# Eight one-scalar compares in place of one broadcast compare, for the destination one-hots of a graph network's gather stages

## The chip, the cores and the metric

One core of a Trainium2 chip runs the whole program. The metric is the device time of one execution in microseconds (us). The engines are named as the profile names them: PE (TensorE), DVE (VectorE), ACT (ScalarE), POOL (GpSimd) and SP (SyncE, here only a queue for transfers).

## What is computed

A stack of four graph layers over 6250 nodes with 128 features and 106250 edges that are sorted by their destination. Each layer ends in a layer norm over x plus the layer's result:

```python
msgs = edge_weight[:, None] * x[src]                       # layer 0
h = relu(segment_sum(msgs, dst) @ W0.T + b)
h = segment_sum((x @ W1)[src] * norm, dst)                 # layer 1, twice, with W1 and W2
h_EV = concat([h_E, x[src], x[dst]])                       # layer 2
h = relu(relu(h_EV @ W1 + b1) @ W2 + b2) @ W3 + b3
dh = segment_sum(h, dst) / count                           # then norm, a 128-512-128 MLP, norm
h1 = segment_sum(x[dst], src) / degree                     # layer 3 (weighted)
out = concat([x, h1]) @ W
```

## The kernel before

The edges are padded and cut into 832 chunks of 128, an edge to a partition. As the destinations are sorted, all edges of a chunk fall into a window of 128 nodes that begins at the chunk's first destination. A segment sum is therefore a product on PE: the 128 gathered rows of a chunk times a 128x128 one-hot matrix O, whose row e has its one where `iota` equals `dloc[e]`, the destination of edge e counted from the window's start. The product is a piece of 128 columns that DVE adds into the accumulator `acc` at the window's place.

Chunks go in halves of eight (`HALF = 8`): 52 iterations (`ITERATIONS`) with the halves b = 0 and 1, each half with buffers of its own: `G[b]` for the gathered rows, `O[b]` for the one-hots, `IX[b]` for the indices. Four gather stages run like this, one after the other: k = 0 (rows of the input, weighted), 1 and 2 (rows of `table`, the two convolutions), and the edge stage, here called stage 3 (rows of `table_p`). Between them lie short dense stages in groups of seven blocks. The last part of the program scatters (L506) and makes no such one-hots.

POOL issues the gathers. `gather_half` (L443) waits for the half's indices in `IX[b]` (written by ACT, L524) and for the buffer `G[b]` to be free (the sums of the same half one iteration earlier; in the edge stage the first product L1235), and then issues eight indirect DMAs, one a chunk. Each takes one column of `IX[b]` as its 128 indices and brings 128 rows of 512 B. The transfer lands later and raises `gathered[k][b]`.

PE waits for the one-hot (`onehot[k][b]`) and for the gathered rows and makes the eight products of a half (L1162). DVE waits for them (`summed`), adds them one after the other (L816; in stage 0 also a row of counts, L820; in stage 2 also three operations a batch, L832, L836 and L838, that look for repeats), and then makes the one-hots of the same half for the next iteration: `make_onehot`, L799. So eight chunks' one-hots are one tensor_tensor over 1024 elements per partition: `iota` repeated along the chunks against the half's eight columns of `dloc`, each repeated along its chunk. Both inputs and the output lie in SBUF. In every gather stage this is done once a half: 104 times (two more in stages 0 to 2, ahead of what is used).

In the edge stage a half is two batches of four chunks (`BATCH = 4`), and DVE's order is written out by hand in `edge_iteration`: adds of an older batch (L985), `spread` (L962, another one-hot, read from PSUM), an add, on every second step `edge_onehot` (L968), then `max_h2` (L976), which PE's window sums (L1253) wait for. `edge_onehot` waits first until the sums that used its buffer are done. `along` and `over` are the two helpers that repeat a tile by a stride of zero; a scalar operand of tensor_scalar is instead one value per partition. The setup makes two 128x128 matrices, L767 and L768, by a tensor_scalar with one scalar per partition.

Of the kernel before, what the change touches and what calls it, by code (L numbers as in the profile page):

```python
# [24 lines left out]
HALF = 8  # L25
# [14 lines left out]
def gnn_program(nc, x, edge_attr_t, first_dst, dst_t, src_t, weight_t, w0_t, w1, w2, e_w1, e_w2, e_w3,  # L40
                e_wd1, e_wd2, w_last, row_vectors, e_b1, e_b2, e_bd1, out):
    f32, bf16, i32, u32 = mybir.dt.float32, mybir.dt.bfloat16, mybir.dt.int32, mybir.dt.uint32
    ALU = mybir.AluOpType
    ACT = mybir.ActivationFunctionType
    AX = mybir.AxisListType
    ds = bass.ds

    with ExitStack() as ctx:
        def sb(name, shape, dt=f32):
            return ctx.enter_context(nc.sbuf_tensor(name, shape, dt))  # L50

        def sem(name):
            return ctx.enter_context(nc.semaphore(name))
# [19 lines left out]
        dloc = sb("dloc", [P, CHUNKS_AHEAD])  # L73
# [18 lines left out]
        iota = sb("iota", [P, P])  # L92
# [16 lines left out]
        def in_space(at, *shape):  # L109
            n = shape[0] * shape[1]  # L110
            return space[:, at:at + n].rearrange("p (a b) -> p a b", b=shape[1])

        G, Gw, O, Win = ([in_space((2 * n + b) * HALF * P, HALF, P) for b in range(2)] for n in range(4))
# [59 lines left out]
        onehot = [[sem(f"onehot{k}{b}") for b in range(2)] for k in range(3)]  # L173
# [35 lines left out]
        o_made = sem("o_made")  # L209
# [31 lines left out]
        def bank(n, k=1):  # L241

            return ps[:, n:n + k, :].rearrange("p a b -> p (a b)")
# [4 lines left out]
        def along(ap, n=P):  # L248

            return ap.unsqueeze(2).broadcast_to([ap.shape[0], ap.shape[1], n])  # L250

        def over(ap, n):

            return ap.unsqueeze(1).broadcast_to([ap.shape[0], n, ap.shape[1]])
# [7 lines left out]
        def window_starts(eng, kind, c, n):  # L262

            _, starts = nc.values_load_multi_w_load_instructions(
                first[0:1, ds(c, n)], engines=[kind], min_val=0, max_val=NODES - 1,
                skip_runtime_bounds_check_because="destinations are node numbers")
            return list(starts)
# [483 lines left out]
        def _(dve):  # L751
# [32 lines left out]
            for z in range(2):  # L784
                last = nc.vector.tensor_tensor(dloc[:, z * half_c:(z + 1) * half_c],
                                               dloc[:, z * half_c:(z + 1) * half_c],
                                               bank(z)[:, 0:half_c], ALU.subtract)
# [7 lines left out]
            dve.wait_ge(setup_dloc, 2)  # L795
            step(nc.vector.tensor_tensor(vec[:, VB3, :], vec[:, VB3, :], bank(1)[:, 0:P], ALU.add))

            def make_onehot(k, i, b):
                nc.vector.tensor_tensor(O[b], over(iota[:], HALF),  # L799
                                        along(dloc[:, ds(i * 2 * HALF + b * HALF, HALF)]),  # L800
                                        ALU.is_equal).then_inc(onehot[k][b], 1)

            def sums(k):

                per = 2 * (HALF * (2 if k == 0 else 1) + (6 if k == 2 else 0))
                for b in range(2):
                    make_onehot(k, 0, b)
                with dve.Fori(0, ITERATIONS) as i:
                    step.enter(i, per)
                    for b in range(2):  # L810
# [37 lines left out]
                        if k == 0:  # L848
                            step.wait(0)
                        dve.sem_inc(added[k][b], 1)  # L850
                        make_onehot(k, i + 1, b)
                    step.leave(ITERATIONS)

# [111 lines left out]
            def edge_onehot(i, b, t):  # L965
                if not (type(t) is int and t < 4):
                    dve.wait_ge(e_summed, t - 2)
                nc.vector.tensor_tensor(O[b][:], over(iota[:], HALF),  # L968
                                        along(dloc[:, ds(i * 2 * HALF + b * HALF, HALF)]),
                                        ALU.is_equal).then_inc(o_made, 1)  # L970

            def max_h2(t, par):
                dve.wait_ge(h2_product, t + 1)
# [17 lines left out]
            def edge_iteration(i, start, end):  # L991
                for s in range(4):
                    t = i * 4 + s
                    if s == 3:
                        adds = edge_adds(i, 0, t - 3)
                    elif not start:
                        adds = edge_adds(i - 1, s + 1, t - 3)
                    else:
                        adds = iter(())
                    next(adds, None)  # L1000
                    if not (end and s == 3):
                        spread(t + 1, (s + 1) % 2)
                    next(adds, None)
                    if s % 2 == 0:
                        edge_onehot(i, s // 2, t)
                        next(adds, None)
                    if not (start and s == 0):
                        max_h2(t - 1, (s + 1) % 2)
                    for _ in adds:
                        pass  # L1010
# [402 lines left out]
```

## Time and profile before

| | |
|---|---|
| median of three runs | 6757.12 us (6756.76 to 6759.2) |
| span of the profiled execution | 6751.5 us |
| busy: POOL | 4744.5 us, 70% |
| busy: PE | 3966.1 us, 59% |
| busy: DVE | 2822.7 us, 42% |
| busy: ACT | 1023.1 us, 15% |

The span runs from the first to the last instruction of one execution. That execution's own time was not given; the median stands 5.6 us above its span, which is what lies around the program. A duration in the profile is that of one instruction, or the sum where several of one kind follow each other without a pause; consecutive instructions of one engine overlap a little at their ends.

### The profile page before, as it was taken

How to read it: one execution, taken by the hardware profiler on the slowest of the kernel's cores; microseconds unless marked ns; L12 is line 12 of the kernel's file. 1: busy time of each engine (PE TensorE's matmuls, PEld its weight loads, DVE VectorE, ACT ScalarE, POOL GpSimd, SP SyncE). 2: the span in 40 equal slices, each digit the busy share in tenths (PEclk: the TensorE clock that was granted, in tenths of full speed). 3: DMA queues.
4: the chain of work that ended last, by engine and by line, in shares of the span. 5: the costliest groups of instructions: out<-in, count | busy, mean ns of one | idle time of the engine just before them, and what ended most of it. 6: DMA issues, size and time to landing. Idle time of an engine off the chain costs nothing.

```text
span 6751.5 us, 88522 instructions
## 1 busy us (share of the span) xinstructions
PE 3966.1 (59%) x20060; PEld 3249.2 (48%) x20060; DVE 2822.7 (42%) x7164; ACT 1023.1 (15%) x3215; POOL 4744.5 (70%) x4229
## 2 busy tenths in 40 slices
PE   4565556433333344444445888888886666666663
PEld 3444444333333333333334887888754445444453
DVE  4444444233333356666665555555562111111114
ACT  2222222100000000000002111111132222222222
POOL 7777775377777757777773777777417888888882
PEclk8667766556565665556556999999885555555556
DMA  3111111311111111111112455455305555555554
GB/s 83 50 50 49 51 50 39 113 51 51 51 50 51 49 53 47 47 48 49 48 48 73 140 141 142 142 145 142 94 19 75 71 70 74 70 72 71 70 70 104
DMA packets 567518, 491.81 MB, mean 73 GB/s; under 512 B 107258, under 2 KB 492794, under 8 KB 567491
## 3 DMA queue, kind: packets, MB, share of 16 engines
q0 software_dynamic: 226304, 273.32, 21.7%
q1 hardware_dynamic: 329044, 201.77, 10.9%
q10 hardware_dynamic: 12144, 16.42, 0.7%
q8 instruction: 10, 0.16, 0.0%
q14 instruction: 16, 0.13, 0.0%
HBM read 402.90 MB, written 88.22 MB: 73 GB/s over the span
## 4 chain that ended last, share of the span: by engine, by line
DMA 24%; POOL 21%; PE 21%; issue 14%; DVE 2%; ACTq 0%; ACT 0%; SPq 0%; POOLq 0%; DVEq 0%
POOL space L443 14%; DMA sums<-R,RX 13%; DMA space<-table,IX 7%; PE ps L1162 7%; POOL sums L506 7%; PE ps L1234 3%; PE ps L1235 3%; PE ps L1244 2%; DMA space<-table_p,IX 2%; PE ps L1253 2%; PE ps L1233 2%; DMA space<-sums 1%; PE ps L1221 1%; DVE acc L1092 1%; PE ps L1303 1%
## 5 line engine op out<-in xcount | busy, mean ns | idle before, releaser
L443 POOL DMA_INDIRECT space<-table,IX x1664 | 1704.0, 1024 | 622.9 <-issue 522.3
L1162 PE MATMUL ps<-space 128*128 128x128 f32 x4992 | 1155.1, 425 | 1438.6 <-DMA space<-table,IX 986.0
L1162 PEld LDWEIGHTS ps<-space 128*128 128x128 f32 x4992 | 1073.7, 327 | 1547.5 <-DMA space<-table,IX 571.4
L506 POOL DMA_INDIRECT sums<-R,RX x832 | 1286.1, 1546 | 274.5 <-issue 127.4
L816 DVE TENSOR_TENSOR acc<-acc,ps 128x128 f32 x2496 | 715.2, 287 | 1328.1 <-PE ps L1162 1194.8
L443 POOL DMA_INDIRECT space<-table_p,IX x832 | 835.7, 1004 | 338.4 <-issue 268.7
L443 POOL DMA_INDIRECT space<-in_x,IX x832 | 827.9, 995 | 282.9 <-issue 281.7
L1333 PE MATMUL ps<-Mw,ET 128*128 128x129 f32 x1664 | 425.8, 436 | 493.7 <-ACT R L713 493.7
L1079 DVE TENSOR_TENSOR ET<-ps,srcF 128x512 f32<-128x512 f32 x208 | 143.9, 692 | 1180.3 <-PE ps L1333 1180.3
L1333 PEld LDWEIGHTS ps<-Mw,ET 128*128 128x128 f32 x1664 | 370.6, 327 | 548.1 <-issue 548.1
L524 ACT COPY IX<-srcI 128x8 int32 (+1 forms) x424 | 82.2, 195 | 3053.9 <-DMA space<-table,IX 2198.8
L1323 PEld LDWEIGHTS ps<-space,OT 128*128 128x128 f32 x1664 | 368.1, 326 | 176.0 <-issue 174.9
L1323 PE MATMUL ps<-space,OT 128*128 128x128 f32 x1664 | 428.8, 439 | 4.0 <-DMA space<-table_x 4.0
L799 DVE TENSOR_TENSOR space<-iota,dloc 128x1024 f32<-128x1024 f32 x318 | 389.9, 1227 | 87.1 <-DVE acc L816 53.1
L458 POOL TENSOR_TENSOR rstd<-var,minus_half 128x7 f32<-128x7 f32 x42 | 62.2, 1482 | 478.2 <-DVE var L865 478.2
L1149 PE MATMUL ps<-rows,pick_src 3*128 3x512 bf16 x208 | 115.0, 554 | 403.4 <-DVEq L847 401.1
L1234 PE MATMUL ps<-space,EW 128*128 128x128 f32 x1664 | 351.7, 296 | 0.0
L1235 PE MATMUL ps<-OT,space 128*128 128x128 f32 x1664 | 350.6, 296 | 0.0
L1233 PE MATMUL ps<-ident,space 128*128 128x128 f32 x832 | 255.2, 307 | 157.9 <-DMA space<-table_p,IX 116.9
L985 DVE TENSOR_TENSOR acc<-acc,ps 128x128 f32 x832 | 235.1, 283 | 196.0 <-DVE acc L985 118.4
L832 DVE TENSOR_TENSOR H<-ps,srcF 128x512 f32<-128x512 f32 x208 | 143.9, 692 | 395.0 <-PE ps L1162 390.7
L976 DVE TENSOR_TENSOR H<-ps,minus_b 128x512 f32<-128x512 f32 x208 | 143.8, 691 | 377.7 <-PE ps L1244 364.2
(149 smaller groups left out, 5557.0 us busy)
## 6 DMA issues: line engine op xcount, KB each, us to landing
space<-in_edge_attr_t SPq DMA_DIRECT2D x104, 512.0 KB
space<-table_q SPq DMA_DIRECT2D x832, 64.0 KB
space<-table_x SPq DMA_DIRECT2D x832, 64.0 KB
space<-table,IX POOLq DMA_INDIRECT x1664, 2.5
space<-in_x,IX POOLq DMA_INDIRECT x832
space<-table_p,IX POOLq DMA_INDIRECT x832
sums<-R,RX POOLq DMA_INDIRECT x832, 3.4
sums<-zeros ACTq DMA_DIRECT2D x40, 322.5 KB, 5.4
```

The costliest lines, as they stand in the source:

```text
L443: pool.indirect_dma_start(G[b][:, j, :], None, table, bass.IndirectOffsetOnAxis(ap=IX[b][:, j:j + 1].bitcast(u32), axis=0),).then_inc(gath ...
L506: pool.indirect_dma_start(sums_d[j], bass.IndirectOffsetOnAxis(ap=RX[q][:, j:j + 1].bitcast(u32), axis=0), R[q][:, j, :], None, compute_op ...
L799: nc.vector.tensor_tensor(O[b], over(iota[:], HALF), along(dloc[:, ds(i * 2 * HALF + b * HALF, HALF)]), ALU.is_equal).then_inc(onehot[k][b ...
L816: step.go(nc.vector.tensor_tensor(acc[:, ds(starts[j], P)], acc[:, ds(starts[j], P)], bank(2 * b, 2)[:, j * P:(j + 1) * P], ALU.add))
L832: step.go(nc.vector.tensor_tensor(eq[:], blocks_of(bank(4 + q), P, BATCH), along(srcF[:, ds(c + q * BATCH, BATCH)]), ALU.is_equal))
L985: step.go(nc.vector.tensor_tensor(acc[:, ds(n0, P)], acc[:, ds(n0, P)], bank(5 + s % 2)[:, j * P:(j + 1) * P], ALU.add))
L1162: last = mm(bank(2 * b, 2)[:, j * P:(j + 1) * P], rows[:, j, :], O[b][:, j, :], start=True, stop=True)
L1233: mm(to, G[b][:, q * BATCH + j, :], ident[:], start=True, stop=False, is_transpose=True)
L1234: mm(to, EW1[:, 0, :], Gw[b][:, q * BATCH + j, :], start=False, stop=False)
L1235: last = mm(to, Win[b][:, q * BATCH + j, :], OT[par][:, j, :], start=False, stop=True)
L1323: last = mm(bank(2 + par)[:, j * P:(j + 1) * P], OT[par][:, j, :], Win[b][:, q * BATCH + j, :], start=True, stop=True)
L1333: last = mm(bank(4, 2)[:, j * 256:j * 256 + ROW], ET[par][:, j, :], Mw[par][:, j, :], start=True, stop=True)
```

## The change

The one-hots of a half are written by eight tensor_scalar operations, one a chunk, instead of one tensor_tensor. Each compares `iota` (128 elements per partition) with one column of `dloc` as its scalar per partition and writes one chunk of `O[b]`. Only the last of the eight raises the semaphore. What is computed, the buffers, the waits and the order around it are the same.

```diff
+            def window_onehot(i, b):
+                for j in range(HALF):
+                    last = nc.vector.tensor_scalar(O[b][:, j, :], iota[:], dloc[:, ds(i * 2 * HALF + (b * HALF + j), 1)],
+                                                   None, ALU.is_equal)
+                return last
+
             def make_onehot(k, i, b):
-                nc.vector.tensor_tensor(O[b], over(iota[:], HALF),
-                                        along(dloc[:, ds(i * 2 * HALF + b * HALF, HALF)]),
-                                        ALU.is_equal).then_inc(onehot[k][b], 1)
+                window_onehot(i, b).then_inc(onehot[k][b], 1)
...
             def edge_onehot(i, b, t):
                 if not (type(t) is int and t < 4):
                     dve.wait_ge(e_summed, t - 2)
-                nc.vector.tensor_tensor(O[b][:], over(iota[:], HALF),
-                                        along(dloc[:, ds(i * 2 * HALF + b * HALF, HALF)]),
-                                        ALU.is_equal).then_inc(o_made, 1)
+                window_onehot(i, b).then_inc(o_made, 1)
```

## Rows read from the trace of the kernel before

**Rows 1.** Busy times by stretch, one gather stage a line, stages 0 to 3.

```profile
core 0: us, PE busy (x) PEld busy (x) DVE busy (x) ACT busy (x) POOL busy (x), PEclk, DMA share, GB/s
30.00:1124.00 1094.00, 634.29 (x3334) 507.44 (x3335) 486.83 (x1757) 271.92 (x927) 827.75 (x832) 0.73 0.19 51
1279.00:2357.00 1078.00, 385.15 (x1648) 358.99 (x1648) 364.06 (x927) 20.34 (x103) 814.03 (x832) 0.58 0.20 52
2410.00:3567.00 1157.00, 498.44 (x1856) 377.04 (x1854) 711.59 (x1545) 20.33 (x103) 889.87 (x832) 0.57 0.18 48
3679.00:4837.00 1158.00, 996.74 (x7574) 921.21 (x7575) 578.94 (x1323) 149.64 (x308) 835.36 (x832) 0.92 0.50 142
```

**Rows 2.** POOL's gathers in each stage's stretch: busy, mean ns, idle before.

```profile
L443 POOL DMA_INDIRECT space<-in_x,IX x832 | 827.9, 995 | 282.9 <-issue 281.7 <-ACT IX L524 1.2
L443 POOL DMA_INDIRECT space<-table,IX x832 | 814.1, 979 | 302.9 <-issue 256.3 <-ACT IX L524 46.6
L443 POOL DMA_INDIRECT space<-table,IX x832 | 889.9, 1070 | 320.0 <-issue 266.0 <-DMA table<-T 54.0
L443 POOL DMA_INDIRECT space<-table_p,IX x832 | 835.7, 1004 | 338.4 <-issue 268.7 <-PE ps L1235 47.6 <-DMA table_q<-space 16.3
```

**Rows 3.** Timeline of stage 2, POOL and DVE around a one-hot.

```profile
3005.89 0.94 POOL L443 DMA_INDIRECT space<-table,IX  x1 [0.30 <-issue]
...
3006.85 1.23 DVE L799 TENSOR_TENSOR space<-iota,dloc 128x1024 f32<-128x1024 f32 x1 [0.24 <-DVE acc L816]
3007.13 1.76 POOL L443 DMA_INDIRECT space<-table,IX  x1 [0.30 <-issue]
3009.20 0.94 POOL L443 DMA_INDIRECT space<-table,IX  x1 [0.30 <-issue]
```

**Rows 4.** Timeline of stage 2 around L832 and L836.

```profile
3000.39 0.94 POOL L443 DMA_INDIRECT space<-table,IX  x1 [0.30 <-issue]
3000.66 0.69 DVE L832 TENSOR_TENSOR H<-ps,srcF 128x512 f32<-128x512 f32 x1 [3.88 <-PE ps L1162]
...
3001.49 0.69 DVE L836 TENSOR_TENSOR H<-H,lower 128x512 f32<-128x512 f32 x1
3001.64 1.36 POOL L443 DMA_INDIRECT space<-table,IX  x1 [0.30 <-issue]
```

**Rows 5.** Timeline of stage 0, two one-hots in a row.

```profile
44.61 0.94 POOL L443 DMA_INDIRECT space<-in_x,IX  x1 [0.30 <-issue]
...
45.43 2.36 DVE L799 TENSOR_TENSOR space<-iota,dloc 128x1024 f32<-128x1024 f32 x2
45.85 1.62 POOL L443 DMA_INDIRECT space<-in_x,IX  x1 [0.30 <-issue]
```

**Rows 6.** Timeline of the first two gathers of the program, then stage 1's first.

```profile
29.62 1.03 DVE L774 TENSOR_TENSOR V<-srcF,XT 128x832 f32<-128x832 f32 x1
29.86 1.94 POOL L443 DMA_INDIRECT space<-in_x,IX  x1 [17.07 <-issue]
30.68 0.23 DVE L776 TENSOR_SCALAR minus_b<-vec 128x128 f32<-128x128 f32 x1
30.83 0.22 DVE L777 COPY T<-eb 128x128 f32<-128x128 f32 x1
31.08 0.59 DVE L778 CAST dloc<-rowI 128x832 f32<-128x832 int32 x1
31.59 0.59 DVE L779 CAST stage<-first 1x832 f32<-1x832 int32 x1
...
1278.88 1.03 POOL L443 DMA_INDIRECT space<-table,IX  x1 [39.57 <-ACT IX L524]
```

**Rows 7.** Timeline of the end of stage 2's dense part.

```profile
3657.83 5.43 POOL L480 MEMSET acc<- 128x6400 f32 x1
3658.17 6.51 DVE L875 TENSOR_SCALAR T<-A,mv,rstd 128x128 f32<-128x128 f32 x7 [1.85 <-POOL rstd L458]
```

**Rows 8.** Timelines of DVE: tensor_scalar with one and with two scalars.

```profile
12.67 0.27 DVE L767 TENSOR_SCALAR ident<-iota,iop 128x128 f32<-128x128 f32 x1
12.87 0.27 DVE L768 TENSOR_SCALAR lower<-iota,iop 128x128 f32<-128x128 f32 x1
...
1184.43 1.89 DVE L875 TENSOR_SCALAR X<-A,mv,rstd 128x128 f32 x7 [1.71 <-POOL rstd L458]
...
4948.89 2.33 DVE L875 TENSOR_SCALAR B<-ps,mv,rstd 128x128 f32<-128x128 f32 x7 [1.71 <-POOL rstd L458]
```

**Rows 9.** Waits in stage 3's stretch: who waited for whom, us, times, longest.

```profile
DVE H L976 <- PE ps L1244: 359.5, 156, 6.8
PE ps L1233 <- DMA space<-table_p,IX: 116.9, 42, 7.8
POOL space L443 <- PE ps L1235: 47.6, 37, 2.6
```

## Prediction

> **What bounds the kernel now.** I read the busy times stage by stage first. The four gather stages last 1094, 1078, 1157 and 1158 us [rows 1], 4487 of the 6751.5 us, and all one-hots of the change are made there. DVE, the engine that the change touches, is busy for 364 to 712 us of each and PE for 385 to 997, so neither seems full; POOL is busy for 814 to 890. Then POOL's gathers by stage [rows 2]: 832 in each, and the idle time before them is almost all "issue", some 0.30 us before each one [rows 3], which is POOL's own step to the next. Busy and idle time together make 1111, 1117, 1210 and 1174 us, which is the stage with the wait that leads into it. So in stages 0 to 2 POOL runs from the first gather to the last with nothing but its own steps between them, and every ns of a gather is a ns of the kernel. Only in stage 3 does it wait for another engine within the stage: 47.6 us, 37 times, for PE's first product [rows 9].
>
> What matters is then what a gather costs. An undisturbed one takes 0.94 us [rows 3, 4], but the means are 995, 979, 1070 and 1004 ns [rows 2]. Over 944 ns that is 832 x 0.051 = 42 us, 29, 105 and 50: 226 us of stretched gathers. The timeline shows what stretches them. The one-hot of 3006.85 ends at 3008.08. The gather that POOL begins inside it, at 3007.13, takes 1.76 us and ends at 3008.89, 0.82 after the one-hot's end; the next is plain again [rows 3]. L836, the other operation whose two inputs lie both in SBUF, does the same: it ends at 3002.18, and the gather from 3001.64 ends at 3003.00, again 0.82 later. L832 from 3000.66, one of whose inputs is in PSUM, touches nothing, though it overlaps the gather of 3000.39 [rows 4]. So a gather needs something from SBUF at its start (it takes its indices there), gets it only when a tensor_tensor with two SBUF inputs is over, and needs 0.82 us from then on. A gather that began ahead of the tensor_tensor isn't hurt: that of 44.61 still ran when a one-hot began at 45.43, and took 0.94 [rows 5].
>
> Going through the gathers one by one by this mark (the end lies 0.82 us behind the end of a one-hot), 355 of 3328 are stretched by a one-hot: 78, 98, 97 and 82 in the four stages, by 42, 29, 68 and 51 us; rows 3 show one of them. In stage 2 another 141, by 37 us, belong to L836 (one stands in rows 4) and stay. The tensor_tensor one-hots thus cost POOL 42 + 29 + 68 + 51 = 190 us, 0.46 us for each of the 416. It is this sum that the change can win, and nothing of it is seen in DVE's busy time.
>
> **The change part by part.** *DVE.* The one-hot removed takes 1.23 us [rows 3]. Of the eight operations that come, the nearest row is the pair L767, L768: 128 elements against one scalar per partition, 0.27 us each, 0.20 from start to start [rows 8]. A train of eight is 7 x 0.19 + 0.27 = 1.6 us. With two scalars seven take 1.89, so 0.27 a step [rows 8]; that is the upper bound, 7 x 0.27 + 0.34 = 2.2 us. The address of the scalar now changes eight times instead of once, but L875 computes moving addresses too, and is in the bound. I take 1.6 us, as one scalar is what is used: DVE gets 0.4 us more per one-hot, 416 x 0.4 = 166 us in all. What hides it in stages 0 to 2 is that a half takes POOL 10.4 to 11.1 us and DVE 3.5 to 6.9 (364 and 712 us over 104 halves [rows 1]), and that the one-hot is for the iteration after. I cost it at nothing there. Without that cover it would be the 166 us. In stage 3 `max_h2` is queued right behind it on DVE, and PE's window sums wait for that. DVE waited 359.5 us before `max_h2` [rows 9], 156 of 208 times, so in a quarter of the steps it is the late one. If the 0.4 us lands on PE there, that is 52 x 0.4 = 21 us at most, and PE has 116.9 us of waits for gathered rows to take it up [rows 9]. I take nothing and keep 20 us for the range.
>
> The Trainium skill, "VectorE: DVE Perf Modes", section on the TRN2 errata, speaks against the change: each SBUF operation pays a fixed latency, so many small tiles pay it many times, and it asks for tiles of 512 elements or more. The trace agrees, with 0.20 us a step for 128 elements against 1.23 for 1024; but it prices DVE, which isn't what ends last here.
>
> *POOL, what goes.* The 190 us above: in stages 0 to 2 139 us straight off the path, in stage 3 51 us.
>
> *POOL, what comes.* The trace shows no tensor_scalar train beside gathers, so I bound its cost. A tensor_scalar from SBUF isn't read like a tensor_tensor: seven from SBUF take 1.89 us where seven from PSUM take 2.33 [rows 8], so I read it as a faster form, and this form and POOL exclude each other in writing also: the L875 operations issued from 3658.17 on stood until POOL's memset was over at 3663.26 [rows 7] (seven of them took 6.51 us instead of 1.89). What this does to a gather is shown once, in the first of the program [rows 6]. L774, two SBUF inputs, ends at 30.65; by the mark the gather should end at 31.47, and it ends at 31.80. 0.08 of these 0.33 us are that of a first gather, which stage 1's shows (1.03 against 0.94). 0.25 us remain, while the one-input operations L776 to L779 ran from 30.68 to beyond 31.80 with hardly a gap. A gather that was stopped all that time could not have ended before 32. So it touches the shared way rarely after its start: about once. The nearest row for the read at the start is the pair of one-hots: the first ends at 46.66, the second at 47.79, and the gather of 45.85 ends at 47.47, 0.82 behind the first [rows 5]. POOL gets its turn between two operations that follow without a pause.
>
> So the train is a thing with a door every 0.19 us. In 1.6 us of it 1.6 / 1.25 = 1.3 gathers begin, each waits 0.1 us on the mean at its start and once more at the later touch: 1.3 x 2 x 0.1 = 0.26 us per one-hot, against 0.46 now. Bounds: below, 0 (the trace leaves open that the short reads are never met). Above, 1.6 us, everything stopped; between them, by the share seen in the first gather, 0.25 us per 1.1 us, 0.37 per train (0.5 with the whole 0.33). I take 0.26, which the two rows nearest to it support, rows 5 and 6.
>
> *Sum.* Stages 0 to 2: 139 - 312 x 0.26 = 58 us won. Stage 3: 51 - 104 x 0.26 = 24, of which I count half, 12, since POOL already waits there for PE [rows 9] and will wait longer when it is earlier. Together 70 us. Span 6751.5 - 70 = 6681.5; the median lies 5.6 above the span, so 6687 us (6757.1 - 70).
>
> **The rivals.**
>
> *The train doesn't open (slower).* If POOL is let in only when DVE stops, a gather that begins in the train waits for its end. The start falls every 1.25 us, the train is 1.6 long, so one always falls in, and it waits 1.6 - 0.62 = 1.0 us: 416 x (1.0 - 0.46) = 225 us more, 6980. It turns on whether the shared way is handed over between two operations 0.19 us apart; with a mean wait over 0.46 the change loses. For it: two operations of DVE both in the faster form without a pause were never seen to let POOL in, rows 5 are of the other form, and L776 and L777 in rows 6 can be read either way. Against it: rows 5, and that the two casts L778 and L779 followed each other without a pause till 32.18 while the gather ended before.
>
> *The gather is stopped throughout.* 1.6 us per train less what is in the issue gaps, 1.3: 416 x (1.3 - 0.46) = 350 us, 7107; with all 1.6, 7230. This is what the Trainium skill says in "SBUF — State Buffer", "Who interferes with whom": an operation in a two-port mode, which tensor_scalar can enter, and a GpSimd instruction exclude each other for the whole instruction, while a tensor_tensor with two SBUF inputs stops only GpSimd's reads. The last part the trace confirms (rows 3 and 4); for the first, rows 7 agree for a memset, and rows 6 show a loss of 0.25 us only for a gather.
>
> *It evens out.* At the 0.37 us per train of the first gather's share, stages 0 to 2 win 139 - 115 = 24 and stage 3 half of 13: 30 us won, 6727. At 0.5 it is 17 us lost in stages 0 to 2, 6774. Between 0.41 and 0.49 no change can be told.
>
> *Nothing of it is met.* At 0 us: 139 + 25 to 51 won, 6567 to 6593.
>
> **How the numbers follow.** The forecast case, doors and few touches, 6640 to 6735: 0.50. Nothing met: 0.07. Evens out: 0.15. The train doesn't open: 0.23. Stopped throughout: 0.05. Faster by over 0.2% (13.5 us, about what a measurement of this kernel tells from no change): 0.58; within: 0.14; slower: 0.28. The range must reach over the closed train, as it holds 0.23: 6600 to 6985. The likeliest case's own range is 6640 to 6735.
>
> **What would show it.** L799 and L968 as a tensor_scalar line of some 3370 operations, 8 in 1.6 us. The gathers' means by stage: 995, 979, 1070, 1004 now; forecast 976, 976, 1021, 976 (944 + 104 x 0.26 / 832 = 33 ns, and 44 for L836). A mean over 1060 in stages 0 and 1 is the closed train, and over 1100 the full stop. Single gathers inside a train: a stretch of 0.1 to 0.3 us is the door, one that ends 0.82 behind the train's end is the closed train. In stage 3 POOL's wait for L1235 should grow from 47.6 by some 12 us. I'd be wrong at the root if POOL began to wait for PE or DVE in stages 0 to 2.

## The result, and the profile after

The changed kernel takes 6530.15 us (median of four, 6526.14 to 6552.14) against 6756.94 (four, 6752.96 to 6759.2): 0.968 of the time before, with an interval of 0.966 to 0.969. That is 220 us faster between the two profiled spans, 6751.5 and 6531.6. The forecast was 70 us, and the result lies under the range's lower end of 6600. The sign and the place were right; the size was not. (The 5.6 us that the section on the time before puts between a median and a span mixes two executions: here an execution's own time, 6533.45, stands 1.9 us over its span. The forecast is not touched, as it is the median less 70.)

The stages of the changed kernel, in the view of [rows 1]:

```profile
core 0: us, PE busy (x) PEld busy (x) DVE busy (x) ACT busy (x) POOL busy (x), PEclk, DMA share, GB/s
28.00:1087.00 1059.00, 619.50 (x3339) 497.02 (x3339) 535.11 (x2488) 271.91 (x927) 791.59 (x832) 0.74 0.20 52
1241.00:2296.00 1055.00, 382.36 (x1648) 356.11 (x1648) 411.86 (x1647) 20.33 (x103) 787.72 (x832) 0.59 0.20 53
2350.00:3409.00 1059.00, 499.29 (x1856) 376.51 (x1856) 755.94 (x2266) 20.33 (x103) 792.10 (x832) 0.57 0.20 52
3525.00:4621.00 1096.00, 954.88 (x7593) 878.65 (x7594) 623.82 (x2046) 150.33 (x309) 787.74 (x832) 0.96 0.53 150
```

From each stage's first gather to the end of its last, the spans were 1093.7, 1077.5, 1155.8 and 1157.8 us and are 1057.7, 1053.5, 1058.1 and 1095.3 (worked out from the traces' starts and durations, as are all stage spans and sums of stretch below; stretch is what a gather takes over 944 ns, counted where it takes over 955). The differences, 36, 24, 98 and 63 us, are the whole 220. DVE is busier in each stage, by 44 to 48 us. POOL's gathers, as in [rows 2]:

```profile
L443 POOL DMA_INDIRECT space<-in_x,IX x832 | 791.6, 951 | 281.6 <-issue 281.6
L443 POOL DMA_INDIRECT space<-table,IX x832 | 787.7, 947 | 305.3 <-issue 265.7 <-ACT IX L524 39.5
L443 POOL DMA_INDIRECT space<-table,IX x832 | 792.1, 952 | 321.6 <-issue 266.0 <-DMA table<-T 55.6
L443 POOL DMA_INDIRECT space<-table_p,IX x832 | 787.8, 947 | 323.8 <-issue 262.0 <-PE ps L1237 40.0 <-DMA table_q<-space 16.3
```

The means are 951, 947, 952 and 947 ns where the forecast had 976, 976, 1021 and 976. So the stretch hasn't been halved; it is gone: 6.5, 2.7, 6.9 and 2.9 us by stage, of 42.9, 29.1, 104.6 and 50.7. The idle time before the gathers is the same within 3 us in stages 0 to 2. In stage 3 it fell from 338.4 to 323.8 us; 8 of these 15 us are the wait for PE's first product (now L1237), which went from 47.6 to 40.0 us and did not grow.

The one-hots' line as a group, and a train of eight in the timeline, as in [rows 3]:

```profile
L800 DVE TENSOR_SCALAR space<-iota,dloc 128x128 f32<-128x128 f32 x3376 | 711.1, 297 | 87.8 <-DVE acc L820 53.7 <-DVE count_row L824 26.8 <-ACT acc L554 7.3
```

```profile
2010.66 1.66 DVE L800 TENSOR_SCALAR space<-iota,dloc 128x128 f32<-128x128 f32 x8 [0.27 <-DVE acc L820]
2011.03 0.94 POOL L443 DMA_INDIRECT space<-table,IX  x1 [0.30 <-issue]
...
2020.72 1.66 DVE L800 TENSOR_SCALAR space<-iota,dloc 128x128 f32<-128x128 f32 x8 [0.25 <-DVE acc L820]
2021.01 1.01 POOL L443 DMA_INDIRECT space<-table,IX  x1 [0.30 <-issue]
```

Eight take 1.66 us, near the 1.6 that was put in. A gather that begins in the midst of the train is plain (0.94) or gets 0.07 us more (1.01), where one that began early in a tensor_tensor of 1024 got up to 1.04 more (that of 74.59 in the kernel before took 1.98).

### The profile page after: what moved, and what is told of

Same layout as the page of the kernel before. It is cut to its first block, busy times and chain, and to the rows that moved or that the text cites. A ratio compares the mean times of both kernels' runs of the same rounds, so it can differ in the third digit from the quotient of the medians.

```text
span 6531.6 us, 94360 instructions
## 1 busy us (share of the span) xinstructions
PE 3904.0 (60%) x20060; PEld 3188.7 (49%) x20060; DVE 3010.8 (46%) x10118; ACT 1023.1 (16%) x3215; POOL 4536.0 (69%) x4229
## 4 chain that ended last, share of the span: by engine, by line
DMA 25%; POOL 22%; PE 19%; issue 15%; DVE 2%; ACTq 0%; ACT 0%; SPq 0%; POOLq 0%; DVEq 0%
POOL space L443 14%; DMA sums<-R,RX 14%; DMA space<-table,IX 7%; POOL sums L506 7%; PE ps L1164 6%; DMA space<-table_p,IX 3%; PE ps L1236 2%; PE ps L1237 2%; PE ps L1246 2%; PE ps L1255 2%; PE ps L1235 2%; DMA space<-sums 1%; PE ps L1223 1%; DVE acc L1094 1%; POOL rstd L458 1%
## 5 line engine op out<-in xcount | busy, mean ns | idle before, releaser
L443 POOL DMA_INDIRECT space<-table,IX x1664 | 1579.8, 949 | 626.8 <-issue 531.7
L443 POOL DMA_INDIRECT space<-table_p,IX x832 | 787.8, 947 | 323.8 <-issue 262.0
L443 POOL DMA_INDIRECT space<-in_x,IX x832 | 791.6, 951 | 281.6 <-issue 281.6
L800 DVE TENSOR_SCALAR space<-iota,dloc 128x128 f32<-128x128 f32 x3376 | 711.1, 297 | 87.8 <-DVE acc L820 53.7
L1236 PE MATMUL ps<-space,EW 128*128 128x128 f32 x1664 | 335.4, 285 | 0.0
L1237 PE MATMUL ps<-OT,space 128*128 128x128 f32 x1664 | 335.1, 285 | 0.0
L1235 PE MATMUL ps<-ident,space 128*128 128x128 f32 x832 | 246.0, 296 | 138.2 <-DMA space<-table_p,IX 124.7
L648 ACT ACTIVATE H<-ps,eb 128x512 f32<-128x512 f32 x208 | 142.9, 687 | 958.2 <-PE ps L1237 920.3
L1236 PEld LDWEIGHTS ps<-space,EW 128*128 128x128 f32 x1664 | 275.9, 207 | 0.0
```

What stands on the lines that cost most here:

```text
L443: pool.indirect_dma_start(G[b][:, j, :], None, table, bass.IndirectOffsetOnAxis(ap=IX[b][:, j:j + 1].bitcast(u32), axis=0),).then_inc(gath ...
L800: last = nc.vector.tensor_scalar(O[b][:, j, :], iota[:], dloc[:, ds(i * 2 * HALF + (b * HALF + j), 1)], None, ALU.is_equal)
L1235: mm(to, G[b][:, q * BATCH + j, :], ident[:], start=True, stop=False, is_transpose=True)
L1236: mm(to, EW1[:, 0, :], Gw[b][:, q * BATCH + j, :], start=False, stop=False)
L1237: last = mm(to, Win[b][:, q * BATCH + j, :], OT[par][:, j, :], start=False, stop=True)
```

## Experiments

Three theories were set against each other. *Hold*: a gather's start waits only while one operation streams its data, and POOL gets its turn in every gap between two operations; the wait per operation then goes with the square of its length, since a longer operation is met more often and holds longer each time. *Form*: it is the tensor_scalar that frees POOL, since it has one SBUF input. And the *prediction's* own reckoning, with a dear train (0.26 us). Each kernel was timed beside the kernel before, whose medians were 6752.9 us (for the two tensor_tensor splits), 6748.5 (for the multiply and the first gather) and 6752.5 (for the others); the ratios below are to these.

### Splitting alone: eight tensor_tensor

```diff
-                    last = nc.vector.tensor_scalar(O[b][:, j, :], iota[:], dloc[:, ds(...j, 1)], None, ALU.is_equal)
+                    last = nc.vector.tensor_tensor(O[b][:, j:j + 1, :], over(iota[:], 1),
+                                                   along(dloc[:, ds(...j, 1)]), ALU.is_equal)
```

> Eight tensor_tensor operations, one a chunk (128 elements, iota against the broadcast column of dloc), in place of the eight tensor_scalar ones; nothing else differs from the changed kernel (6530 us). Hold theory: a gather's start waits only while one operation streams its second SBUF input, 0.13 us of each 0.19 us step, and POOL gets its turn between any two. Mean wait per one-hot 8 x 0.133^2 / (2 x 1.25) = 0.06 us, 24 us in all against some 15 us now: 6535 to 6560 us, gather means 945 to 955 ns. Form theory: it was the tensor_scalar form that freed POOL, and a train of two-input operations without a pause stays closed to its end: 1.0 us per one-hot, 416 us, 6900 us or more.

6543.8 us (6539.5 to 6548.1), 0.968 of the kernel before (0.965 to 0.972). The gathers of this kernel, then a train with two gathers that begin within it:

```profile
L800 DVE TENSOR_TENSOR space<-iota,dloc 128x128 f32<-128x128 f32 x3376 | 723.0, 285 | 86.5 <-DVE acc L820 52.8 <-DVE count_row L824 26.4 <-ACT acc L554 7.3
```

```profile
2007.28 1.71 DVE L800 TENSOR_TENSOR space<-iota,dloc 128x128 f32<-128x128 f32 x8 [0.24 <-DVE acc L820]
2007.64 0.95 POOL L443 DMA_INDIRECT space<-table,IX  x1 [0.30 <-issue]
2008.90 0.95 POOL L443 DMA_INDIRECT space<-table,IX  x1 [0.30 <-issue]
```

The stretch inside one-hots is 32 us in all, where hold expected 24. With both inputs still in SBUF, splitting brings nearly the whole win. The form theory falls for the bulk, and the closed train with it: as a rule the way is handed over between two operations 0.2 us apart. But not always. 21 gathers of this kernel are passed over and wait through further operations of the train, for 10 of the 32 us; the worst is stage 2's first:

```profile
2356.74 2.31 DVE L800 TENSOR_TENSOR space<-iota,dloc 128x128 f32<-128x128 f32 x11
2357.59 2.28 POOL L443 DMA_INDIRECT space<-table,IX  x1 [55.49 <-DMA table<-T]
```

The train ends at 2359.05 and the gather 0.82 later. In the trains of the changed kernel the longest wait is 0.19 us, and one gather alone waits clearly beyond the operation that it met, by 0.09. So the form of the operation is not quite without effect; why a gather is passed over was not looked into. The train takes DVE 1.71 us against 1.66, so at 128 elements the one-scalar form is no faster in practice.

### Half the split: two tensor_tensor of 512

```diff
-                for j in range(HALF):
-                    last = nc.vector.tensor_scalar(...)
+                for j in range(0, HALF, BATCH):
+                    last = nc.vector.tensor_tensor(O[b][:, j:j + BATCH, :], over(iota[:], BATCH),
+                                                   along(dloc[:, ds(...j, BATCH)]), ALU.is_equal)
```

> Two tensor_tensor operations of four chunks (512 elements) in place of the eight tensor_scalar ones. Hold theory: the wait goes with the square of one operation's length: 2 x 0.53^2 / 2.5 = 0.22 us per one-hot, half of the 0.46 of one operation of 1024: about 95 us of stretch in place of 190, so 6600 to 6670 us (the upper end if the repeats search of stage 2 collides again). Form theory: the two follow each other without a pause and cost as one of 1.2 us: 6757 us.

6586.8 us (6586.0 to 6587.7), 0.975 (0.972 to 0.978), a little under the expected 6600, as L836's kind (here 6 us) did not collide again. The stretch by one-hots is 76 us.

```profile
2004.75 1.29 DVE L800 TENSOR_TENSOR space<-iota,dloc 128x512 f32<-128x512 f32 x2 [0.24 <-DVE acc L820]
2005.23 1.03 POOL L443 DMA_INDIRECT space<-table,IX  x1 [0.30 <-issue]
```

The first of the two (0.69 us) ends at 2005.44, and the gather of 2005.23 at 2006.26, 0.82 later, though the second runs on till 2006.04. It is the mark of [rows 3], now taken from the inner boundary. In a series the stretches by one-hots are 190 us for one operation of 1024, 76 for two of 512, 32 for eight of 128; by the square law from 190 they would be 95 and 24, so the law gives the size to about a third. The longest single waits behind these sums are 1.04, 0.53 and (but for the gathers passed over) 0.17 us, each somewhat less than the operation itself takes (1.23, 0.69 and 0.29).

### A wide tensor_scalar

```diff
+            def wide_onehot(i, b):
+                return nc.vector.tensor_scalar(O[b], over(iota[:], HALF), dloc[:, ds(i * 2 * HALF + b * HALF, 1)],
+                                               None, ALU.is_equal)
...
-                window_onehot(i, b).then_inc(onehot[k][b], 1)
+                (window_onehot if k == 0 else wide_onehot)(i, b).then_inc(onehot[k][b], 1)
...
-                window_onehot(i, b).then_inc(o_made, 1)
+                wide_onehot(i, b).then_inc(o_made, 1)
```

> One tensor_scalar over 1024 elements with a single scalar per partition in stages 1, 2 and 3; stage 0 keeps the eight. This leaves out the computation of the one-hots in those stages (all eight chunks get the first one's), so only its time is meant. It should take some 0.7 us, of which it streams 1024/2/0.96 = 0.53. Hold theory: it holds a gather's start for those 0.53 us, 0.53^2 / 2.5 = 0.11 us per one-hot, about half of what two tensor_tensor operations of 512 cost: stretches of 8, 12 and 8 us in stages 1 to 3 (half of 14, 23 and 17), single ones up to 0.5 us, 6545 us. Form theory: one SBUF input doesn't stop the gather's read at all: none above 0.1 us, 6515 to 6530 us.

6567.4 us (6566.6 to 6568.1), 0.973 (0.969 to 0.977). Stages 1 to 3 take 1063, 1070 and 1091 us, with 12, 20 and 16 us of stretch; hold had expected 8, 12 and 8 (and 6545 us). 17 of the 37 us over the changed kernel lie behind stage 3, where nothing differs and executions scatter by as much (what follows stage 3's last gather took 1911 to 1930 us in the kernels of this study). In stage 3 stretch and span do not go together: the stretch grew by 13 us, and the stage is 4 us shorter than in the changed kernel, since POOL's idle time between its gathers fell from 308 to 290. Whether that is the shorter operation on DVE was not separated. Its timeline shows two kinds of stretch:

```profile
2554.91 1.26 POOL L443 DMA_INDIRECT space<-table,IX  x1 [0.30 <-issue]
2555.30 0.75 DVE L805 TENSOR_SCALAR space<-iota,dloc 128x1024 f32<-128x1024 f32 x1 [0.25 <-DVE acc L824]
2556.48 0.94 POOL L443 DMA_INDIRECT space<-table,IX  x1 [0.30 <-issue]
...
2576.86 0.77 DVE L805 TENSOR_SCALAR space<-iota,dloc 128x1024 f32<-128x1024 f32 x1 [0.25 <-DVE acc L824]
2577.42 1.02 POOL L443 DMA_INDIRECT space<-table,IX  x1 [0.30 <-issue]
```

The lower pair is the known mark: the operation ends at 2577.63, the gather at 2578.44, 0.81 later. The longest such wait is 0.53 us. So a tensor_scalar stops a gather's start as a tensor_tensor does, and the form theory falls here too. The upper one is new: the gather began 0.39 us *before* the operation, and still ends 0.12 us behind the operation's end (2556.17 and 2556.05). 44 gathers end by this second mark, by 7 us together; beside the tensor_tensor one-hots, of 512 in the split kernel and of 1024 in the kernel before, none does. So a gather has a second touch, 0.12 us before its end, and of the two forms only the one-scalar form meets it. The Trainium skill, "SBUF — State Buffer", "Who interferes with whom", says that tensor_tensor contends only with GpSimd's reads, and infers that making descriptors needs the write side, which a two-port operation holds as well. The two marks agree with both halves of that, if the first is the reading of the indices. That the other side is blocked for the whole of its instruction is not what these rows show: a gather is stopped at two points, and an operation that holds neither of them lets it pass.

### The train twice

```diff
+                for twice in range(2):
                     for j in range(HALF):
-                    last = nc.vector.tensor_scalar(O[b][:, j, :], iota[:], ...)
+                        to = O[b][:, j, :] if twice else (ET[b][:, j, :] if j < BATCH else Mw[b][:, j - BATCH, 0:P])
+                        last = nc.vector.tensor_scalar(to, iota[:], ...)
```

> Every one-hot train of the changed kernel is made twice, first into tiles that are free in these stages, then into its place: sixteen tensor_scalar operations, 3.2 us in place of 1.6. Hold theory: POOL loses another 15 us of stretch, and DVE's 1.6 us more are covered in stages 0 to 2, which stay within 10 us of 1058, 1054 and 1058 us (stage 2 may move more by the phase of its repeats search); stage 3 may lose some tens of us, since max_h2 is queued behind the train. The prediction's 0.26 us per train would give 108 us more; DVE's time on the path 416 x 1.6 = 660 us more.

6558.1 us (6556.7 to 6559.5), 0.971 (0.967 to 0.976), 28 us over the changed kernel. Stages: 1065.8, 1061.9, 1064.9 and 1099.6 us, so 8, 8, 7 and 4 us more. The stretch grew from 19 to 48 us, by 29: all of it. A further train costs 29 / 416 = 0.07 us, twice what the first costs and what hold expected (15 us), and a quarter of the 0.26 of the prediction. The longest waits in these trains are 0.13 us; by the square law a train then costs 8 x 0.13 x 0.13 / 2.5 = 0.054 us, and the two measured prices lie on either side of it: where the gathers' starts fall against the operations counts as much as the law. DVE was given 160 us more in each stage (its busy time is 696, 574, 917 and 781 us), 640 in all, and none of it reached the path, in stage 3 neither:

```profile
3546.00:4645.00 1099.00, 950.74 (x7585) 874.38 (x7586) 780.80 (x2869) 149.82 (x308) 798.13 (x832) 0.97 0.52 149
```

The cover that the prediction named for DVE's 166 us holds with room for five times as much.

### Undoing one part each

```diff
-                window_onehot(i, b).then_inc(o_made, 1)
+                nc.vector.tensor_tensor(O[b][:], over(iota[:], HALF),
+                                        along(dloc[:, ds(i * 2 * HALF + b * HALF, HALF)]),
+                                        ALU.is_equal).then_inc(o_made, 1)
```

> The edge stage's one-hots undone (one tensor_tensor of 1024 elements), stages 0 to 2 as in the changed kernel. If each stage's win comes from its own one-hots: stages 0 to 2 stay at 1058, 1054 and 1058 us, the edge stage goes from 1095 back to about 1155 with PE's granted clock back from 0.96 to 0.92 to 0.93, and the whole to 6590 us. If half of that stage's win had been hidden by POOL's waits for PE, as predicted, only some 25 us come back.

6582.5 us (6576.9 to 6588.0), 0.975 (0.971 to 0.979). Stages 0 to 2 stay at 1059.1, 1054.6 and 1058.8; the edge stage goes to 1145.9, 51 us more, with 46.5 us of stretch back (50.7 in the kernel before). The other 12 of the stage's 63 us do not come back.

```profile
3528.00:4674.00 1146.00, 984.00 (x7600) 907.50 (x7600) 580.61 (x1327) 150.51 (x309) 832.87 (x832) 0.94 0.50 143
```

And the other part, the tensor_tensor back in `make_onehot`:

> The other part undone: stages 0 to 2 with the tensor_tensor one-hots, the edge stage with the eight tensor_scalar ones. By the stages' own spans: 36 + 24 + 98 us come back, 6690 us, and the edge stage stays at 1092 to 1095 us. Stage 2 should again show gathers stretched by L836's kind, which the changed kernel had lost without that line being touched.

6686.5 us (6678.4 to 6688.7), 0.989 (0.986 to 0.992): 156 us back, of 158 by the spans. Stages 1096.4, 1076.3, 1153.4 and 1095.3. In stage 2:

```profile
L443 POOL DMA_INDIRECT space<-table,IX x832 | 887.8, 1067 | 320.8 <-issue 265.6 <-DMA table<-T 55.2
```

Of its 101.5 us of stretch 67 lie in one-hots and 35 in the multiply by `lower` (L836 before). So each stage's win comes from its own one-hots, all but those 12 us of stage 3.

### The multiply that was not touched

In the kernel before, 37 us of stretch lay in L836; in the changed one 3, in 46 gathers. This edit takes it away: one scalar_tensor_tensor a chunk that reads PSUM and only one tensor from SBUF. In place of the multiply comes a tiny operation, whose result is not used.

```diff
-                                    step.go(nc.vector.tensor_tensor(
-                                        eq[:], blocks_of(bank(4 + q), P, BATCH),
-                                        along(srcF[:, ds(c + q * BATCH, BATCH)]), ALU.is_equal))
+                                    for z in range(BATCH):
+                                        last = nc.vector.scalar_tensor_tensor(
+                                            eq[:, z, :], bank(4 + q)[:, z * P:(z + 1) * P],
+                                            srcF[:, ds(c + (q * BATCH + z), 1)], lower[:], ALU.is_equal, ALU.mult)
+                                    step.go(last)
...
-                                    step.go(nc.vector.tensor_tensor(eq[:], eq[:], over(lower[:], BATCH), ALU.mult))
+                                    step.go(nc.vector.tensor_scalar(trash[:], iop[:], float(NODES), None, ALU.add))
```

In the kernel before:

> The kernel before, with its tensor_tensor one-hots, but the repeats search of stage 2 reads no two SBUF inputs: L832 and L836 become four scalar_tensor_tensor operations that read PSUM and compare and multiply at once. By the mark at the gathers' ends 37 us of stage 2's 105 us of stretch belong to L836: the kernel should win about 37 us (6720) and stage 2 become 1119 us. Phase theory: what L836 costs depends on where the one-hots' stretches put it against the gathers, so the win may lie anywhere from 0 to 60 us, and the one-hots' own 68 us change with it.

6694.1 us (6681.3 to 6708.3), 0.992 (0.990 to 0.994). Stage 2 falls from 1155.8 to 1094.0 us, 62 where the mark gave 37:

```profile
L443 POOL DMA_INDIRECT space<-table,IX x832 | 828.5, 996 | 320.6 <-issue 265.6 <-DMA table<-T 55.0
```

The one-hots, untouched in this kernel, cost 43 us there instead of 68. So the costs of the two sources are not independent. Whether the multiply's stretches had pushed gathers into the one-hots, or the new lengths of DVE's operations moved them, this run does not separate. In the changed kernel:

> The same edit in the changed kernel. There 46 gathers end by the mark of L840 (L836 before), by 3 us together: 6527 us, no change that can be told. It is also a try for a faster kernel: DVE saves some 0.3 us a batch in stage 2, but POOL bounds that stage. If the 37 us of the kernel before still had to be paid somewhere, it would win them here.

6530.0 us (6518.8 to 6541.2), 0.967 (0.961 to 0.973), stage 2 at 1058.4: nothing left to win, and no kernel faster than the changed one. That leaves why L840 (L836 before) is harmless. The test shifts it against the gathers:

```diff
                                     dve.wait_ge(src_bc, i * 4 + (2 * b + q + 1))
+                                    if q == 0:
+                                        nc.vector.tensor_tensor(
+                                            H1[0][:], blocks_of(bank(4 + q), P, BATCH),
+                                            along(srcF[:, ds(c + q * BATCH, BATCH)]), ALU.is_equal)
```

> The changed kernel with one more operation of 0.69 us on DVE (PSUM and SBUF input, result unused) ahead of the repeats search in every half of stage 2. Phase theory: in the changed kernel all gathers of a half start 1.25 us apart and L840 falls between two starts by its phase alone; shifted by 0.7 us it meets a start and stretches up to 0.6 us, so stage 2 gets 20 to 100 us longer (at most 208 x 0.6 = 125) and the other stages stay. Rival: L836's stretches went since the one-hots no longer push the gathers about, whatever the phase: stage 2 stays within 10 us of 1058.

6563.3 us (6556.3 to 6570.2), 0.972 (0.966 to 0.977). Stage 2 takes 1085.4 us, 27 more, with the multiply (here L844) in 169 gathers by 30 us; the other stages stay within 4 us.

```profile
L443 POOL DMA_INDIRECT space<-table,IX x832 | 820.3, 986 | 321.3 <-issue 265.1 <-DMA table<-T 56.2
```

```profile
2701.54 0.69 DVE L844 TENSOR_TENSOR H<-H,lower 128x512 f32<-128x512 f32 x1
2701.71 1.35 POOL L443 DMA_INDIRECT space<-table,IX  x1 [0.30 <-issue]
...
2711.97 0.69 DVE L844 TENSOR_TENSOR H<-H,lower 128x512 f32<-128x512 f32 x1
2712.24 1.24 POOL L443 DMA_INDIRECT space<-table,IX  x1 [0.30 <-issue]
```

With most gathers 1.25 us apart, DVE's sequence keeps its place against them. In the changed kernel 172 of the 208 multiplies begin less than 0.6 us after the point where a gather can be stopped (0.12 us after its start), and so are over, or nearly, before the next gather's; in the phase run only 14 are, in the kernel before 41. The multiply of the changed kernel does little harm by luck of its place. The phase theory is shown, and its rival, no change in stage 2, refuted.

### The first gather

```diff
+            pool.wait_ge(setup_dloc, 1)
             gathers(0, x, scaled)
```

> The changed kernel, but POOL begins its first gather only after DVE's setup operations up to L779. In both kernels that gather took 1.94 us beside them, 0.25 us more than the 0.82 us mark and the 0.08 us of a first gather explain; the prediction took these for a second touch that one-input operations had held up. If so, the first gather now takes 1.03 us, as in stage 1. If the 0.25 us are part of a program's very first gather (code or tables fetched), it takes about 1.27 us with no DVE operation beside it.

One execution, 6524.5 us. The first gather, with no operation of DVE beside it:

```profile
32.47 0.57 DVE L780 CAST stage<-first 1x832 f32<-1x832 int32 x1
...
34.10 1.20 POOL L443 DMA_INDIRECT space<-in_x,IX  x1 [21.32 <-issue]
35.61 0.97 POOL L443 DMA_INDIRECT space<-in_x,IX  x1 [0.30 <-issue]
```

1.20 us is 0.26 over a plain one. So, by this one execution, of the 0.33 us in [rows 6] 0.26 belong to the program's first gather, and not the 0.08 of stage 1's first. The 0.07 that remain fit the second mark: L778 ends at 31.67 and the gather 0.12 later, at 31.80.

## Why the prediction was wrong in size

**What bounds the kernel: right.** The four stages are POOL's, gather behind gather, and each ns of a gather counted. The 190 us of stretch by the one-hots was read rightly: undoing either part brings it back.

**DVE: right.** 1.66 us per train against the 1.6 put in, and at nothing on the path. The Trainium skill's rule for tiles of 512 elements and more ("VectorE: DVE Perf Modes", TRN2 errata) is true for DVE, whose one-hot went from 1.23 to 1.66 us, and points the wrong way for the kernel: the tile of 1024 was what hurt.

**The price of the train, 0.26 us: wrong, and the largest error.** Measured are 14.6 us of stretch in one-hots, 14.6 / 416 = 0.035 us. That makes 69 of the missing 150 us in stages 0 to 2 (81 priced, 12 measured) and 24 in stage 3. (With what follows, the parts add to 154; they are counted gather by gather and the spans are not.) The prediction's term was 1.3 gathers x 2 touches x 0.1 us. The first factor was right: 571 gathers began in an operation of a train, 1.4 a train. The wait at the start was too large: 14.6 / 571 = 0.026 us on the mean, since even the longest waits are 0.13 us (two gathers 0.16 and 0.19), most starts met none, and a good part of the rest were short; by the square law it should have been 0.13 x 0.13 / (2 x 0.2) = 0.04. And the second touch of each gather, put at the same price, is real but hardly met: 206 gathers that began ahead of a train had this point inside one of its operations, always more than 0.16 us before the operation's end, and none was stretched. For it the prediction had one row, the first gather, and read a cost of the program's first gather as contention. So of the two touches one counted, and 1.4 x 1 x 0.026 is the price found. A better comparison was at hand, for the rows gave the lengths: a hold is at most as long as its operation, and by the square law from the 0.46 us of 1024 elements eight short ones cost 0.46 / 8 = 0.06 us.

**L836's 37 us stay: wrong.** They fell to 3, which makes another 34 us. The prediction took a stretch that depends on phase for a fixed cost of its line. The phase run shows that it comes back when the line is moved, and the merged one that its cost and that of the one-hots do not simply add.

**Stage 3, half of the win lost to the wait for PE: wrong.** The span fell by 63 us, more than its 48 us of stretch; 12 were forecast. Of the 51 us missing here 24 are the train's price, 12 the half that was taken off, and 15 came on top. These 15 are POOL's idle time between the gathers of the stage, which was to grow and fell from 322 to 308 us, the wait for PE in it from 47.6 to 40.0. It is hardly chance of one execution: it is 313 to 322 us in the three kernels with the tensor_tensor of 1024 in this stage and 290 to 309 in the nine without. The cause stays open. The clock granted to PE in the stage moved too: 0.92 of full before and 0.96 after, that is 84% and 92% of the time at 2.4 GHz and the rest at 1.2; 0.94 with the tensor_tensor back in that stage alone, 0.97 when only stages 0 to 2 were undone. PE's busy time for the same products fell from 997 to 955 us. Faster products may set POOL free earlier, but the clock may as well follow the shorter stage as cause it, and PE's wait for gathered rows did not shrink (116.9 and 124.7 us). No run holds one of the two fixed.

**A reading of [rows 4] that did not carry.** L832 was taken as harmless because the gather of 3000.39 was plain beside it. But that gather began ahead of L832, and in [rows 5] such a one was plain beside a one-hot too, so the row says nothing of L832. The conclusion holds all the same: in the kernel before 69 gathers began inside an L832, and none of them is stretched.

**The rivals.** The train that stays closed (0.23) is refuted by the changed kernel itself, whose gathers in a train wait 0.19 us at most, and the full stop (0.05) with it; for a train of tensor_tensor the 21 gathers that were passed over show that it can stay closed for a while. "Nothing of it is met" (0.07) was nearest and still too timid, as it kept L836's cost.

## What to carry to other kernels

Where POOL issues gathers back to back, look at the spread of their durations and at what DVE ran when the long ones began: an operation with two SBUF inputs, or a long one-input one, holds up a gather's start until it ends, and no wait in the profile shows it: the gather itself looks longer. The cost goes roughly with the square of the operation's length (190, 76 and 32 us here for pieces of 1024, 512 and 128), so cut such operations into pieces, as long as DVE has room for the fixed part of each. And take a stretch that depends on phase as shared among its causes; removing one can take another away, or bring it to a new place.

## What the runs showed of the hardware that was not expected

A gather of 128 rows was stopped by DVE at two points: at its start, by tensor_tensor with both inputs in SBUF and by tensor_scalar alike, with 0.82 us to go from there; and 0.12 us before its end, by tensor_scalar from SBUF (44 gathers beside the wide one) and not by tensor_tensor (none beside those of 512 and 1024). In all runs no more than 0.3 us of stretch a stage lies outside these two marks. An operation with one input in PSUM did not stop it (69 gathers that began inside an L832). The hand-over between two operations 0.2 us apart can fail: 21 gathers in trains of tensor_tensor were passed over, once for 1.33 us. The very first gather of the program took 0.26 us longer with no operation of DVE beside it (one execution). For 128 elements a train of tensor_tensor runs as fast on DVE, 1.71 us for eight, as one of tensor_scalar, 1.66.
